# First attention: products that nobody reads, issued on TensorE ahead of four of its waits in a step

## The edit

`keep_busy` issues products of two weight tiles that are already in memory, 128 rows by 512 columns, into a bank that the next real product overwrites; nothing reads them. It is called with three products ahead of the ranks, three behind them and so ahead of the scores of set 1, four behind the transposes of the next step, ahead of the scores of set 2, and four ahead of the routing's logits. The first three places act from step 2 on; the fourth from step 1 on.

```diff
+            def keep_busy(bank, times):
+
+                for _ in range(times):
+                    nc.tensor.matmul(bank[:], wo[0][:, 0, 0:P], wo[0][:].rearrange("p k c -> p (k c)"), start=True, stop=True)
+
             def step(t, u, first=False, more=True):
                 if not first:
                     project_out(t - 1, 1 - u)
                 if not isinstance(t, int) or t >= 2:
+                    keep_busy(proj_banks[0], 3)
                     routing.ranks(pe, t - 2, proj_banks[0])
+                    keep_busy(proj_banks[1], 3)
                 scores(t, u, 1, 0)
                 scores(t, u, 1, 1)
                 outputs(t, u, 0)
                 if more:
                     transpose_hn(t, t + 1)
+                    if not isinstance(t, int) or t >= 2:
+                        keep_busy(proj_banks[1], 4)
                 scores(t, u, 2, 0)
...
                 if not first:
                     if more:
                         pe.wait_ge(k_ready[1], PAR * (t + 2))
+                        keep_busy(proj_banks[1], 4)
                     routing.logits(pe, t - 1, proj_banks[1])
```

## The computation

```python
x = x + _L0_attn_ref(_layernorm(x), Wqkv, bqkv, Wout, bout, slopes)   # causal, linear, decayed
...
logits = x @ gate_weight.T                     # 32 experts, of the normalised x
probs = softmax(logits)
top_vals, top_idx = top_k(probs, 8)            # then those up to a share of 0.8 are kept
```

## The kernel as it stood

| | |
|---|---|
| time, median of 3 runs (lowest, highest) | 2572.8 us (2569.9, 2576.4) |
| the profiled execution: its time, its span | 2574.29 us, 2572.6 us |
| PE busy over the span | 2137.4 us, 83% |
| DVE busy over the span | 1704.4 us, 66% |
| 258 to 322 us (first attention): PE, DVE, POOL busy of 64 us | 55.95, 46.90, 40.31 us |
| granted TensorE clock in stretches of 64 us from 194 to 450 us | 0.78, 0.69, 0.70, 0.73 |
| 1250 to 2100 us (a later stage): PE busy of 850 us, granted clock | 753.31 us, 0.99 |
| 200 to 450 us: `la_weighted` (16 a step) on DVE | x142, mean 549 ns |
| 200 to 450 us: POOL idle before its scatters with nothing waited for | 41.5 us |
| 200 to 450 us: POOL waiting for DVE (`la_veps`, `rf_veps`, `la_xb`) | 18.3, 16.2, 10.9 us |

### One profiled run, no edit

The page is one execution under the profiler, slowest core; times in us unless marked ns, Lnnn a source line. Parts: engine busy times, 40 slices in busy tenths (PEclk is TensorE's granted clock), DMA queues, the critical chain, the costliest instruction groups (busy, mean ns, idle before and its releaser), DMA issues. The chain is left out here.

```text
span 2572.6 us, 55234 instructions
## 1 busy us (share of the span) xinstructions
PE 2137.4 (83%) x14820; PEld 1843.1 (72%) x14820; DVE 1704.4 (66%) x4711; ACT 1150.7 (45%) x3713; POOL 1050.5 (41%) x1237
## 2 busy tenths in 40 slices
PE   5488888729999999179888888998888889379988
PEld 4366676618777788068878787887878888379977
DVE  5377777724666544177877787777778778476656
ACT  3011111004444444066656566666666666343322
POOL 3166666651111111466545445555555510230054
PEclk9677667759999999589999999999999999789989
DMA  9777776256555555523222222222222200533364
GB/s 314 286 276 278 273 266 248 99 171 182 170 171 169 179 182 175 160 48 54 50 50 54 49 50 49 53 46 49 54 55 51 54 18 18 170 110 114 114 194 138
DMA packets 220187, 337.08 MB, mean 131 GB/s; under 512 B 25403, under 2 KB 154043, under 8 KB 218811
## 3 DMA queue, kind: packets, MB, share of 16 engines
q1 hardware_dynamic: 164083, 238.84, 28.3%
q0 software_dynamic: 53504, 92.32, 15.2%
q10 hardware_dynamic: 2304, 2.36, 0.3%
HBM read 139.69 MB, written 193.74 MB: 130 GB/s over the span
## 5 line engine op out<-in xcount | busy, mean ns | idle before, releaser
L1814 ACT ACTIVATE ga_probs<-bank,ga_bias 128x128 f32<-128x128 f32 (+1 forms) x512 | 214.9, 434 | 240.9 <-DVE ga_bias L1953 240.7
L316 POOL DMA_INDIRECT first_rows_by_expert<-rf_rows,rf_idx x256 | 249.8, 976 | 81.3 <-issue 77.7
L453 PE MATMUL bank<-gu,fe_xT 128*128 x1152 | 263.0, 351 | 7.9 <-issue 7.4
L1583 POOL DMA_INDIRECT ga_even_sum<-first_results_by_expert,ga_places_now x128 | 224.3, 1752 | 63.7 <-issue 36.3
L453 PEld LDWEIGHTS bank<-gu,fe_xT 128*128 128x128 f32 x1152 | 181.2, 190 | 86.8 <-issue 86.6
L1676 PE MATMUL bank<-ga_kr,ga_q 128*128 128x128 f32 (+1 forms) x1024 | 212.2, 331 | 17.3 <-issue 12.2
L436 POOL COPY fe_weight<-fe_xb 128x1 f32 x288 | 54.6, 190 | 407.0 <-DMA fe_xb<-first_rows_by_expert 378.2
L531 DVE SCALAR_TENSOR_TENSOR fe_gated<-fe_silu,fe_weight,bank 128x96 f32<-128x96 f32 x288 | 90.5, 314 | 179.4 <-ACT fe_silu L505 125.3
L1822 ACT ACTIVATE ga_probs<-ga_probs,ga_rinv 128x128 f32<-128x128 f32 (+1 forms) x512 | 207.8, 467 | 0.0
L1583 POOL DMA_INDIRECT ga_odd_sum<-first_results_by_expert,ga_places_now x128 | 191.9, 1499 | 39.0 <-issue 36.9
L1360 POOL DMA_INDIRECT rows_by_expert<-ro_rows,ro_idx x64 | 64.6, 1009 | 321.9 <-DVE ro_idx L1336 307.2
(11 more groups left out here) (360 smaller groups left out, 6892.4 us busy)
## 6 DMA issues: line engine op xcount, KB each, us to landing
rows_by_expert<-zeros SPq DMA_DIRECT2D x8, 9472.0 KB, 35.9
fe_xb<-first_rows_by_expert SPq DMA_DIRECT2D x288, 144.0 KB, 2.1
first_results_by_expert<-fe_y SPq DMA_DIRECT2D x144, 256.0 KB, 2.4
ex_xb<-rows_by_expert SPq DMA_DIRECT2D x80, 128.0 KB, 2.0
results_by_expert<-ex_y SPq DMA_DIRECT2D x80, 128.0 KB, 1.7
gu<-in_gu SPq DMA_DIRECT2D x1, 6144.0 KB, 21.9
gu<-in_gu SPq DMA_DIRECT2D x4, 1408.0 KB, 11.0
la_xin<-in_x SPq DMA_DIRECT2D x16, 256.0 KB, 9.0
```

The costliest lines, as they stand in the source:

```text
L316: self.nc.gpsimd.indirect_dma_start(out=by_expert[:, :], out_offset=bass.IndirectOffsetOnAxis(ap=self.idx[:, b, k, s:s + 1], axis=0), in_= ...
L453: last = nc.tensor.matmul(gu_banks[b % 2][:, 0:GU0], xT[:, b % TURNED, k, :], w["gu"][:, bass.ds(e, 1), k, :], start=(k == 0), stop=(k == ...
L1583: nc.gpsimd.indirect_dma_start(out=sums[half][:, k], out_offset=None, in_=results_by_expert[:, :], in_offset=bass.IndirectOffsetOnAxis(ap= ...
L1814: last = nc.scalar.activation(probs[:, r, c], s[:, c], ACT.Exp, bias=bias[:, r, tile:tile + 1], accum_out=rsum[:, r, tile:tile + 1])
```

## Measured

Change in run time: -1.1%.

The changed kernel takes 2546.4 us in the median of 4 runs (2542.33 to 2548.26), the kernel before 2574.6 us in 4 runs on the same chip (2569.9 to 2577.16). The ratio is 0.989, with a 95% interval of 0.9871 to 0.991. The profiled execution after spans 2540.6 us.

What follows compares the result with a forecast made beforehand. The prediction took the first attention to be held by TensorE's low clock where VectorE waits for scores. Winning 3 us a step over 14 steps, 42 us, from 2572.8 us gave 2531 us, with a range of 2500 to 2575 us.

Steps and rivals of the forecast that it cites:

- Low clock comes from the short idle gaps: First attention: TensorE's granted clock of about 0.72 results from short idle gaps in each step; the later, busier stage holds 0.99.
- All four waits count, 3.5 us of gaps filled by 3.3 us of products: First attention: TensorE's gaps, 3.5 us a step, lie where 14 new products go, taking 3.3 us at the high clock.
- 3 us a step from VectorE's waits for scores: First attention: of 5.1 us a step that VectorE waits for scores, an estimated 3 us is won, 42 us over 14 steps.
- the forecast's 3/7.9: First attention: low clock stretches of 15.7 us a step shrink to half; of these 7.9 us, an estimated 3 us counts.
- The floor near 23 us a step, 2503 us in all: First attention: VectorE's own 20.5 us a step and GpSimd's scatters, with 5.1 us of waiting, keep the time at 2503 us.
- The slower side: First attention: clock doesn't rise, products cost 5.9 us a step against 3.5 us gaps, 34 us, giving 2607 us; slower 0.14.

## Afterwards

### Why the prediction was right, with one term too large

**The cause.** The forecast was 2531 us, within 2500 to 2575 us; the time is 2546.4 us against 2574.6 us. The main cause is TensorE's clock in the middle of a step of the first attention, from the scores of set 2 to the routing's logits. At 2.4 GHz this middle takes 11.8 us, at a mean clock of 0.67 it takes 16.6 us, with the same 8.6 us of VectorE's work in it. Over the steps from 125 to 460 us its mean went from 15.0 us at 0.75 to 12.7 us at 0.91, and the stage became 33.0 us shorter. With the same 14 products cut to 32 columns the clock stayed at 0.71 between 200 and 420 us and the time at 2577.0 us. With four products of 512 columns at one place alone, ahead of the scores of set 2, the middle took 12.3 us at 0.96. By the Trainium skill, "TensorE: Matmul & The Clock Gate", section "What's actually happening", the throttled state is the default and activity releases it; this case's runs agree, with 0.71 against 0.89 between 200 and 420 us for products that differ in nothing but their columns.

**Low clock comes from the short idle gaps: held only in part.** The forecast read it from a later stage that is busy for 753.31 of 850 us (89%) at 0.99; but the first attention itself is busy for 192.43 of 220 us (87%) at 0.71, so that comparison did not show it. That no gap had to be long holds: those filled were some 0.5 to 2.2 us each, and products of 512 columns in them raised the clock. The sum of the idle time does not decide. Products of 32 columns in the same gaps took TensorE's waits between 200 and 450 us from 31.0 to 14.7 us and left the clock at 0.71; four of 512 columns ahead of the scores of set 2 alone left 33.0 us of waits and gave 0.85. Products of 512 columns at a place where TensorE does not wait were not tried, so it is open whether they have to lie in a gap.

**All four waits count, 3.5 us of gaps filled by 3.3 us of products: did not hold as it stood.** One place carries the gain. With the four products ahead of the scores of set 2 alone the kernel took 2545.9 us, ratio 0.9889; with the six around the ranks alone 2567.1 us, 0.9975, about a quarter of the gain; with the four ahead of the logits alone 2588.0 us, 1.0053. The sizes were near: by the forecast four products take 0.96 us at 2.4 GHz and 1.68 us at 1.2 GHz, and they took 1.19 and 2.05 us.

**3 us a step from VectorE's waits for scores: too large, the term that was mis-sized.** These waits fell from 5.1 to 3.1 us a step, and the stage by 33.0/14 = 2.4 us for each of the 14 steps, in place of 42/14 = 3. It is not that too little of the low clock went. The forecast had it shrink by half, 7.9 us a step; at 0.72 before and 0.89 after, and steps of 28 and 27 us, it shrank from some 16 to some 6 us. It is that a microsecond at full clock is worth less than the forecast's 3/7.9, as it only counts in the middle of a step. By the means of all steps, the time at 1.2 GHz in a step fell by some 5 us in the middle, which became 2.3 us shorter, and by some 3 us each at the start of a step and in the routing chain (VectorE's choice of experts), which became 0.1 us shorter each: these 8 and 5.8 us belong to VectorE and take the same at a clock of 0.63, 0.80 or 1.00. Three of nine steps still had a middle of 14.9 to 16.4 us at 0.69 to 0.77.

**The floor near 23 us a step, 2503 us in all: not reached by any kernel.** With 25 products a step the clock was 0.98 between 200 and 420 us, most steps took 25.4 to 25.8 us, and the time was 2541.3 us. At that clock VectorE still waited 18.0 us for scores and 9.1 us for the logits in these 220 us, some 3 us a step: projections and scores take their time on TensorE also at 2.4 GHz.

**The slower side: the forecast's case did not come, another did.** It was 2607 us, should the clock not rise and the products cost 5.9 us a step. No kernel showed it. Products of 32 columns left the clock low and cost nothing, but are too short to test it; four of 512 columns ahead of the logits alone left the middle at a clock of 0.77, and the first attention was 5.5 us shorter, not longer. In that run a loss came by another way: the untouched second attention was 17.5 us longer, with a second stop of TensorE of 0.8 to 1.7 us in each pass of its loop, 8.2 us in all. What brings this stop, and the rest of the loss, is open.

**Where luck had a part.** The forecast had 41.8 us of gain and the change gave 28.2 us. It came that near because two errors pulled against each other: more of the low clock went than was forecast (some 10 us a step in place of 7.9), and each microsecond of it was worth less (some 0.24 us in place of 0.38).

### What to carry to other kernels

Where two engines pass work to and fro, split a step at the points where the wait changes sides, and read TensorE's clock in each part: here it only counted in the part where the other engine waits for TensorE, and a mean over the stage hid that: with four products ahead of the scores of set 2 the mean was 0.85 and the stage's last ranks started at 492.3 us, with six around the ranks 0.83 and 511.3 us. Put unread products into the wait just ahead of such a part, and try the places one by one; here four at one place did as much as fourteen at four (2545.9 and 2546.4 us). Before believing a small gain or loss, compare the stages that the edit doesn't touch, as they moved by up to 17.5 us here.

### What the runs showed of the hardware

- The clock fell to 1.2 GHz in a stage whose waits on TensorE were all below 2.3 us, and most near 1 us. Before the change it fell soon after the two waits at the ranks (0.67 and 1.22 us) and in every second step came back only some 17 us later, with a wait of about 0.8 us ahead of set 2 in between; with that one filled (four products there alone, or all fourteen), in about 3 to 7 us in most steps.
- Fourteen products more of 32 columns a step cost nothing that can be measured (ratio 1.0006, 0.9993 to 1.0019). They raised TensorE's busy time between 200 and 420 us from 192.43 to 207.03 us and left its clock at 0.71.
- TensorE stops for about 2 us at the turn of the second attention's loop, with nothing waited for (12.2 us in six passes before). In some kernels a second stop comes up some ten products further on (8.2 us in six passes with the four products ahead of the logits alone, 5.9 us in five with those ahead of set 2 alone, none with all fourteen). In one such pass products take 0.41 us behind it and 0.29 us ahead of it, so the clock has fallen. By the Trainium skill, "Runtime: NRT & Kernel Launch", section "Instruction fetch mechanics", a taken branch whose target isn't at hand forces a fetch before execution goes on. The first stop agrees with that; for the second, that the fetch is its cause is argued, not shown.
